# Attention scores in four 32-row tiles of the array, PV summed outside PSUM, operand rows copied SBUF to SBUF

### What does this kernel compute?

```python
def attention(h):                         # one batch, S=2048, D=128, H=16 heads, HD=8
    q, k, v = h @ Wq + bq, h @ Wk + bk, h @ Wv + bv
    q, k = rope(q), rope(k)               # per head
    scores = einsum('bhqd,bhkd->bhqk', q, k) / sqrt(HD)
    return einsum('bhqk,bhkd->bhqd', softmax(scores), v)

h = layernorm(x) * (1 + ca) + sa
x = x + ga * attention(h)
h = layernorm(x) * (1 + cb) + sb
x = x + gb * ffn(h)                       # 8 experts, I=128, each weighted by a routing weight
```

### Which lines change?

Each score is computed as three accumulated matmuls over 24 rows (25 for the exponentials) instead of one over 72 or 75. The rows of one operand hold its three parts for eight channels (`held`), and the other operand holds one part in all three blocks of eight (`moved`), so three passes over its parts make the nine products. Lanes 0 and 1 (rows 0 and 32) carry the exponential scores, for keys of the lower and the upper half, lanes 2 and 3 (rows 64 and 96) the maximum scores. A step has two halves of three passes, each pass four matmuls in four different row tiles and four different banks. The eight banks are four for the exponentials and four for the maxima. PV of a step goes into an exponential bank after its content has been read, ScalarE copies its 128 columns to SBUF, and GpSimd adds the four pieces of a unit. ScalarE takes the two middle banks of a step in one instruction of 1024 columns. Operand rows are copied from the SBUF tiles with the parts; the DRAM scratch is gone, and each head takes 14 copies instead of 6. VectorE does both reductions of a step ahead of its smaller operations.

```diff
-ROWS = BLOCK * SPLITS
-SHIFT_ROW = ROWS
-ROWS_E = ROWS + SPLITS
+LANE = 32
+SHIFT_ROW = BLOCK
+ROWS_E = BLOCK + 1
...
+def exp_bank(k, half, lane):
+
+    return 1 + 2 * half if lane else 2 * ((k + half) % 2)
+
+
+def exp_slot(k, half, lane):
+
+    return 3 * half if half == lane else 1 + (k + half) % 2
+
+
+def key_tile(g, half, lane):
+
+    return NT // 2 * lane + 2 * g + half
+
+
+def context_bank(k, last):
+
+    return SPARE if last and k > LONE else 2 * (k % 2)
...
-        parts = sb("parts", [P, 2, SPLITS, S], BF16)
-        qk_q = sb("qk_q", [P, 2, S], BF16)
-        qk_k = sb("qk_k", [P, 2, S], BF16)
+        parts_q = sb("parts_q", [P, NB, SPLITS, BANK], BF16)
+        parts_k = sb("parts_k", [P, 2, SPLITS, HALF], BF16)
+        held = sb("held", [P, 2, S], BF16)
+        moved = sb("moved", [P, 2, SPLITS * S], BF16)
...
-            def head_rows(h, b):
-
-                rows_of = head_columns(h)
-                qs = split_dram[0, rows_of]
-                ks = split_dram[1, rows_of].rearrange("d j n -> (d j) n")
-                for r in range(SPLITS):
-                    sp.dma_start(qk_q[r * BLOCK:(r + 1) * BLOCK, b, :],
-                                 qs[:, r:r + 1, :].broadcast_to([HD, SPLITS, S])).then_inc(heads[b], 16)
-                    sp.dma_start(qk_k[r * BLOCK:(r + 1) * BLOCK, b, :], ks).then_inc(heads[b], 16)
...
+            def keys_moved(rows_of, b, lane, done):
+
+                src = parts_k[rows_of, lane - 2].rearrange("d j c -> d (j c)")
+                dst = moved[stay(lane), b, 0:SPLITS * HALF]
+                sp.dma_start(dst, src.unsqueeze(1).broadcast_to([HD, SPLITS, SPLITS * HALF])).then_inc(done, 16)
+
+            def keys_held(rows_of, b, lane, done):
+
+                sp.dma_start(held[stay(lane), b, lane * HALF:(lane + 1) * HALF], parts_k[rows_of, lane]).then_inc(done, 16)
+
+            def query_held(rows_of, b, lane, n, done):
+
+                sp.dma_start(held[stay(lane), b, n * BANK:(n + 1) * BANK], parts_q[rows_of, n]).then_inc(done, 16)
+
+            def query_moved(rows_of, b, lane, n, blocks, done):
+
+                size = SPLITS * BANK
+                src = parts_q[rows_of, n:n + blocks].rearrange("d n j c -> d (n j c)")
+                dst = moved[stay(lane), b, n * size:(n + blocks) * size]
+                sp.dma_start(dst, src.unsqueeze(1).broadcast_to([HD, SPLITS, blocks * size])).then_inc(done, 16)
+
+            def max_rows(h, b):
+
+                for lane in (2, 3):
+                    keys_moved(head_columns(h), b, lane, heads_m[b])
+                    for n in range(NB):
+                        query_held(head_columns(h), b, lane, n, heads_m[b])
+
+            def exp_rows(h, b):
+
+                for lane in (0, 1):
+                    keys_held(head_columns(h), b, lane, heads_e[b])
+                    query_moved(head_columns(h), b, lane, 0, NB, heads_e[b])
...
             def pair(p, first=False, last=False):
                 for ul in range(PAIR_UNITS):
+                    if not last or ul < PAIR_UNITS - 1:
+                        shift_rows(PAIR_UNITS * p + ul + 1, ul + 1)
                     if ul == 0 and not first:
                         sp.wait_ge(p_done, 2 * p * NT * NB)
-                        head_rows(2 * p + 1, 1)
+                        max_rows(2 * p + 1, 1)
+                    if ul == 1:
+                        exp_rows(2 * p + 1, 1)
                     if ul == NB and not last:
                         sp.wait_ge(p_done, (2 * p + 1) * NT * NB)
-                        head_rows(2 * p + 2, 0)
-                    if not last or ul < PAIR_UNITS - 1:
-                        shift_rows(PAIR_UNITS * p + ul + 1, ul + 1)
+                        max_rows(2 * p + 2, 0)
+                    if ul == NB + 1 and not last:
+                        exp_rows(2 * p + 2, 0)
...
+            def add_part(unit, e, i):
+
+                pool.wait_ge(ev_done, UNIT * unit + i + 2)
+                if i > 0:
+                    pool.wait_ge(add_ok, ADDS * unit + i)
+                nc.gpsimd.tensor_tensor(acc[:, e, :], acc[:, e, :], pv_part[:, (e + i) % 2, :],
+                                        ALU.add).then_inc(add_ok, 1)
...
+            def evacuate(p, k, issued, bank, first):
+
+                unit, ul, g = PAIR_UNITS * p + k // UNIT, k // UNIT, k % UNIT
+                act.wait_ge(pv_done, issued)
+                if g == 0:
+                    if not first or ul >= 2:
+                        act.wait_ge(ctxT_ok, unit - 1)
+                    out = acc[:, ul % 2, :]
+                else:
+                    if not first or ADDS * ul + g >= 3:
+                        act.wait_ge(add_ok, ADDS * unit + g - 2)
+                    out = pv_part[:, (ul + g - 1) % 2, :]
+                nc.scalar.copy(out, ps[:, bank, 0:P]).then_inc(ev_done, 1)
...
-                    for i in range(NB):
-                        q = NB * k + i
-                        act.wait_ge(s_full, p * PQ + q + 1)
-                        nc.scalar.activation(probs[:, q % PSLOTS, :], ps[:, exp_bank(q, last), :],
-                                             ACT.Exp, scale=SCALE).then_inc(p_done, 1)
+                    done = p * PQ + NB * k
+                    a = exp_bank(k, 0, 0)
+                    act.wait_ge(s_full, done + 1)
+                    nc.scalar.activation(probs[:, NB * k % PSLOTS, :], ps[:, a, :], ACT.Exp,
+                                         scale=SCALE).then_inc(p_done, 1)
+                    c = NB * k % PSLOTS + 1
+                    act.wait_ge(s_full, done + 3)
+                    nc.scalar.activation(probs[:, c:c + 2, :], ps[:, 1 - k % 2:3 - k % 2, :], ACT.Exp,
+                                         scale=SCALE).then_inc(p_done, 2)
+                    act.wait_ge(s_full, done + 4)
+                    nc.scalar.activation(probs[:, c + 2, :], ps[:, 3, :], ACT.Exp, scale=SCALE).then_inc(p_done, 1)
+                    if k > 0:
+                        evacuate(p, k - 1, step, context_bank(k, last), first)
+                    elif not first:
+                        evacuate(p - 1, PAIR - 1, step, context_bank(k, last), False)
...
-                dve.wait_ge(pv_done, UNIT * (unit + 1))
+                dve.wait_ge(add_ok, ADDS * (unit + 1))
                 if used:
                     dve.wait_ge(x1_ok, unit - 1)
-                nc.vector.transpose(ctxT[:, e, :], ps[:, ACC, 0:P]).then_inc(ctxT_ok, 1)
+                nc.vector.transpose(ctxT[:, e, :], acc[:, e, :]).then_inc(ctxT_ok, 1)
...
+                    if not last or mu < PAIR:
+                        reduce_half(PAIR * p + mu, mu, 0)
+                        reduce_half(PAIR * p + mu, mu, 1)
...
-            def score(tile, mu, i):
+            def max_pass(mu, half, g):
 
                 b = mu // NT % 2
-                if i % 2 == 0 and not (isinstance(tile, int) and tile == 0):
-                    pe.wait_ge(m_done, 2 * tile + i // 2 - 1)
-                mm(ps[:, MB + i, :], qk_q[0:ROWS, b, mu % NT * P:(mu % NT + 1) * P],
-                   qk_k[0:ROWS, b, i * BANK:(i + 1) * BANK], start=True, stop=True).then_inc(m_full, 1)
+                for lane in (2, 3):
+                    row = LANE * lane
+                    ins = mm(ps[:, MB + 2 * half + lane - 2, :], held[row:row + BLOCK, b, mu % NT * P:(mu % NT + 1) * P],
+                             lanes_m(b)[row:row + BLOCK, g, half * BANK:(half + 1) * BANK], start=(g == 0), stop=(g == SPLITS - 1))
+                    if g == SPLITS - 1:
+                        ins.then_inc(m_full, 1)
+
+            def pair_free(tile, half):
+                if tile > 0:
+                    pe.wait_ge(m_done, 2 * tile + half - 1)
...
-            def context(p, k, first=False):
-
-                b, g, step = k // NT % 2, k % UNIT, PAIR * p + k
+            def context(p, k, step, bank, last):
+
+                b, g = k // NT % 2, k % UNIT
                 if k % NT == 0:
                     pe.wait_ge(vh_ok, 2 * p + b + 1)
-                if g == 0 and not (first and k == 0):
-                    pe.wait_ge(ctxT_ok, PAIR_UNITS * p + k // UNIT)
-                pe.wait_ge(p_done, NB * (step + 1))
-                for i in range(UNIT):
-                    kt = UNIT * g + i
-                    slot = probs[:, (NB * k + i) % PSLOTS, :].rearrange("p (b c q) -> p c b q", b=TPB, c=TPB)
-                    for cc in range(TPB):
-                        last = mm(ps[32 * cc:32 * cc + 32, ACC, 0:P].rearrange("p (b q) -> p b q", b=TPB),
-                                  v_head[:, b, kt, :], slot[:, cc], start=(kt == 0), stop=(kt == NT - 1))
-                last.then_inc(pv_done, 1)
+                if bank != SPARE:
+                    pe.wait_ge(p_done, NB * step + 1)
+                else:
+                    pe.wait_ge(p_done, NB * step)
+                    if last and k == LONE:
+                        pe.wait_ge(m_done, 2 * H * NT)
+                    else:
```

(144 more changed lines are left out.)

72 lines of the change are left out of this document (24 added, 48 removed).

### What did one profiled run look like?

The page is one execution under the profiler, slowest core; times in us unless marked ns, Lnnn a source line. Parts: engine busy times, 40 slices in busy tenths (PEclk is TensorE's granted clock), DMA queues, the critical chain, the costliest instruction groups (busy, mean ns, idle before and its releaser), DMA issues.

```text
span 898.8 us, 27199 instructions
## 1 busy us (share of the span) xinstructions
PE 866.2 (96%) x10772; PEld 465.8 (52%) x10772; DVE 758.3 (84%) x1146; ACT 573.4 (64%) x1100; POOL 126.2 (14%) x458
## 2 busy tenths in 40 slices
PE   5789999999999999999999999999999999999897
PEld 3334555555555555555555555555555555565464
DVE  6886888888888888888888888888888888868866
ACT  3425777777777777777777777777777777752221
POOL 4632111111111111111111111111111111210000
PEclk9867999999999999999999999999999999999999
DMA  5342010101010101010101010100010100000000
GB/s 173 86 115 66 2 29 2 29 2 29 2 29 2 29 2 29 2 28 2 28 2 29 2 28 2 28 2 28 2 28 2 28 3 2 3 2 0 13 13 24
DMA packets 21054, 20.82 MB, mean 23 GB/s; under 512 B 6054, under 2 KB 17640, under 8 KB 20952
## 3 DMA queue, kind: packets, MB, share of 16 engines
q1 hardware_dynamic: 19796, 18.56, 7.4%
q10 hardware_dynamic: 1156, 0.72, 0.3%
HBM read 14.30 MB, written 4.19 MB: 21 GB/s over the span
## 4 chain that ended last, share of the span: by engine, by line
PE 90%; DVE 5%; issue 1%; ACT 1%; DMA 1%; POOL 1%; SPq 0%; ACTq 0%; POOLq 0%; DVEq 0%
PE ps L1025 29%; PE ps L1066 28%; PE ps L994 25%; PE ps L1112 2%; PE ps L1098 2%; PE ps L1099 2%; PE ps L942 1%; DVE o_sb L878 1%; DVE m_part L685 1%; DMA w_sb<-in_L_attn_Wk_dram 0%; PE ps L951 0%; PE ps L932 0%; ACT hT L500 0%; POOL probs L370 0%; SPq L296 0%
## 5 line engine op out<-in xcount | busy, mean ns | idle before, releaser
L685 DVE TENSOR_REDUCE m_part<-ps 128x1 f32<-128x1024 f32 x512 | 606.9, 1217 | 87.8 <-PE ps L994 87.0
L555 ACT ACTIVATE probs<-ps 128x512 f32<-128x512 f32 x1024 | 529.7, 602 | 213.9 <-PE ps L1066 213.8
L994 PE MATMUL ps<-qk_k,qk_q 72*128 72x512 bf16 x1024 | 393.6, 388 | 3.0 <-DVE m_part L685 2.4
L1066 PE MATMUL ps<-qk_q,qk_k 75*128 75x512 bf16 x1024 | 390.4, 385 | 0.9 <-DMA qk_q<-mTs 0.9
L1025 PE MATMUL ps<-probs,v_head 128*32 128x128 f32 x8192 | 278.4, 277 | 0.0
L1025 PEld LDWEIGHTS ps<-probs,v_head 128*32 128x32 f32 x8192 | 209.1, 110 | 109.5 <-ACT probs L555 79.9
L1066 PEld LDWEIGHTS ps<-qk_q,qk_k 75*128 75x128 bf16 x1024 | 100.2, 98 | 147.6 <-issue 52.4
L994 PEld LDWEIGHTS ps<-qk_k,qk_q 72*128 72x128 bf16 x1024 | 100.9, 99 | 100.3 <-DVE m_part L685 7.4
L411 POOL TENSOR_TENSOR m_split<-m_max,zeros 128x4 bf16<-128x4 f32 x64 | 12.8, 201 | 564.2 <-DVE m_max L693 564.2
L567 ACT ACTIVATE sg<-ps 128x512 f32<-128x512 f32 x32 | 19.0, 597 | 66.1 <-PE ps L1099 66.0
L1112 PEld LDWEIGHTS ps<-wd_sb,hh 128*128 128x128 f32 x256 | 32.8, 191 | 21.6 <-issue 12.8
(11 more groups left out here) (117 smaller groups left out, 252.4 us busy)
## 6 DMA issues: line engine op xcount, KB each, us to landing
qk_q<-qk_split_scratch SPq DMA_DIRECT2D x45, 96.0 KB
qk_k<-qk_split_scratch SPq DMA_DIRECT2D x45, 96.0 KB
qk_q<-mTs SPq DMA_DIRECT2D x256, 0.8 KB
qk_split_scratch<-parts SPq DMA_DIRECT2D x8, 384.0 KB, 3.7
x_sb<-_attn_hidden_states_dram SPq DMA_DIRECT2D x4, 256.0 KB, 4.6
probs<-in_cos_dram SPq DMA_DIRECT2D x4, 256.0 KB, 7.2
probs<-in_sin_dram SPq DMA_DIRECT2D x4, 256.0 KB, 7.9
out_dram<-o_sb SPq DMA_DIRECT2D x4, 256.0 KB, 2.3
```

What stands on the lines that cost most here:

```text
L555: nc.scalar.activation(probs[:, q % PSLOTS, :], ps[:, exp_bank(q, last), :], ACT.Exp, scale=SCALE).then_inc(p_done, 1)
L685: nc.vector.tensor_reduce(m_part[:, mu // UNIT % 2, mu % UNIT, half:half + 1], ps[:, bank:bank + 2, :].rearrange("p a n -> p (a n)"), AX_X ...
L994: mm(ps[:, MB + i, :], qk_q[0:ROWS, b, mu % NT * P:(mu % NT + 1) * P], qk_k[0:ROWS, b, i * BANK:(i + 1) * BANK], start=True, stop=True).th ...
L1066: mm(ps[:, exp_bank(q, last), :], qk_k[0:ROWS_E, b, kt * P:(kt + 1) * P], qk_q[0:ROWS_E, b, j * BANK:(j + 1) * BANK], start=True, stop=Tru ...
```

### How long did it take before?

| | before |
|---|---|
| median of 3 runs (lowest to highest) | 902.43 us (900.86 to 903.54) |
| the profiled execution: its time, its span | 900.6 us, 898.8 us |
| PE busy | 866.2 us (96%) |
| VectorE busy | 758.3 us (84%) |
| ScalarE busy | 573.4 us (64%) |
| GpSimd busy | 126.2 us (14%) |
| chain that ended last: PE, DVE | 90%, 5% |
| granted TensorE clock | 0.98 |
| DMA | 20.82 MB, mean 23 GB/s |

### Faster or slower?

Run time went up by 9.5%.

The kernel after takes 990.17 us (median of 4 runs, 981.44 to 990.45), the kernel before 902.29 us: a ratio of 1.095, 95% interval 1.089 to 1.101. It is slower, and outside the range of the prediction.

What follows compares the result with a forecast made beforehand. The prediction took a 2.65 us loop through PE and ScalarE, just above VectorE's 2.53, to bound the attention step, set at 2.72. Saving 0.14 us over 249 steps, 35 us, gave 868 us, range 838 to 910.

Steps and rivals of the forecast that it cites:

- the larger copies have a head's 43 us to land: Operand-row copies of each head: enlarged by the change, they were given a head's 43 us to land.
- everything else stays as it was: Outside the changed attention steps: the last seven steps, the projections and the feed-forward part were left unchanged.
- The score matmuls: PE's scores in an attention step: six side-by-side groups at 0.22 us, 1.3 us in place of 1.75.
- The rival that I named: Row tiles overlap incompletely: group 0.30 us, not 0.22; loop 2.9 to 2.95, about 918 us; slower overall given 0.20.
- The new step: Attention step: loop 2.65 us, VectorE's own work 2.53; taken as 2.72 because nearly equal loops disturb each other.
- a loop of ScalarE and PE at 2.65 us: Attention step: second score half, ScalarE's start, double and last exponential, PV copy, signal, then the next second half; 2.65 us.
- The sum: Whole kernel: 0.14 us saved on each of 249 attention steps, 35 us, giving 868 us.
- The last head: End of the attention: the last seven steps were left unchanged in the forecast.

### Why was the prediction wrong?

The forecast was 868 us (838 to 910), and the kernel took 990. What failed is one clause, "the larger copies have a head's 43 us to land", and with it the assumption that everything else stays as it was. The main cause of the loss is what stands behind these copies: the small copies with the row maxima wait for them in SyncE's queue, and PE waits for the maxima. With the same operand copies issued in two portions, four steps apart, the kernel took 919.65 us instead of 990.17.

- *The score matmuls.* I expected four row tiles side by side, six groups at 0.22 us instead of eight matmuls at 0.22. This was right: the groups follow each other every 0.22 us. The rival that I named, incomplete overlap with about 918 us, did not occur.
- *The new step.* I expected a loop of ScalarE and PE at 2.65 us and, with VectorE nearly as long, a step of 2.72. Measured where nothing disturbs it: 2.73, against 2.86 before. The loop was right as well: in a kernel with the stalls removed (the query rows read from DRAM, ScalarE's loop written out, another order in the first head), from 300 to 500 us, PE's weight loads wait for ScalarE and ScalarE for PE, while VectorE is idle for 15 us of the 200. The sum has 0.14 x 224 = 31 us of gain for the 14 heads between the first and the last (35 in all). In that kernel they took 614.5 us against 640.6, a gain of 26.
- *The copies of operand rows.* They do land in time; nobody waits for them. I asked only when they are needed, and not what is issued behind them. The small copies with the row maxima go into the same queue, and PE needs them 4.7 to 5.0 us after VectorE has transposed them, in after as in before. In before they never met a long copy: the six copies of a head, 576 KB from DRAM, were through in 4.1 to 4.7 us, which was just before the transpose. In after 672 KB are issued before the transpose and need 13.4 to 14.0 us, so that in 12 of 14 heads PE waits 2.2 to 4.1 us for the maxima. With the copies in two portions, 70.5 us came back; with their 288 KB parts read from DRAM and nothing moved, the kernel took 912.02 us. Whether the maxima in a queue of their own would do as well was not tried.
- *Why the copies are slow.* A packet of 12288 bytes took 1.90 us from SBUF and 0.63 us from DRAM, in the same copy otherwise. Bytes had doubled, from 576 KB to 1.15 MB a head, but the source weighs more: with it changed alone, the stalls behind these copies were gone. Why SBUF is the slower source here is open. Eight packets are under way at a time, in both forms. The Trainium skill, "DMA: Bandwidth & Descriptors", section "Why a DMA increments its semaphore by 16 and not by 1", says that the number of engines is the largest, up to 16, that divides the slowest dimension of both sides. For 8 source partitions and 24 destination rows that is 8, and the trace agrees.
- *The clock.* I left it out. At the gaps PE's clock fell to 1.2 GHz, for 3.4 or 6.8 us each time and 78.5 us in all in the 14 heads, against none before. It is a consequence of the gaps: with the copies in two portions it was 10.2 us. It explains why steps 12 and 13 are long though the maxima have come; they account for 20 of the 63 us that steps 11 to 14 cost. The Trainium skill, "TensorE: Matmul & The Clock Gate", section "HAM oscillation — how this bites in real kernels", describes the same pattern of DMA waits that each leave a slow stretch behind. The trace agrees: the wait of 4.06 us up to 373.5 us had a stretch at the lower clock until 379.7 us.
- *ScalarE's loop.* The sum has no term for it. In before ScalarE's next instruction came 0.25 to 0.28 us after the jump back, and no step was longer for it; in after it came 2.5 to 2.7 us later, in the five jumps that were followed by another round, and ScalarE is part of the loop that sets the pace. Written out, the kernel took 11.6 us less. So the jump is the cause, but why it takes longer in the new loop is open.
- *The first head.* The sum has no term for this either. It took 68.5 us instead of 51.7. GpSimd had waited for the expert weights before as well, 13.2 us; now their copy stood behind the first copies for the second head, GpSimd waited 25.5 us for it, and the maxima of unit 1 stood behind GpSimd. With another order of the same copies the kernel took 22.6 us less.
- *The last head.* I took its last steps, which have no maxima to compute, as unchanged. The last six intervals between step starts took 18.4 us instead of 14.9, in all the kernels with the change.

Copies in two portions, the loop written out and the other order together gave 894.0 us (877.8 to 897.0), 96 us below after and just below before, so these three account for the loss against before; one by one they gave back 70.5, 11.6 and 22.6 us. The best kernel, with the queries read from DRAM, the loop written out and the other order, took 891.15 us, still 23 above the forecast. The start and the part behind the attention make 12 of these, the 14 heads 5 (614.5 us against 640.6 less 31), and the first head about 5, through a stall that the added copies to DRAM caused there. Open is why the start up to the first step stays 6 us longer and the part behind the attention 5 us. The granted clock is lower in both (0.51 from 40 to 80 us in after where before has 0.62; 0.83 where before has 1.00 in the first 20 us behind the attention), but no run isolates it. That instructions come late behind long packets is inferred from the packet records and from the gaps that went with the long packets; it was not tried alone.

### What carries over to other kernels?

When a change moves transfers or makes them larger, look for what is issued behind them in the same queue. Compare the time that the queue takes to drain with the slack of the smallest urgent copy, and not only with the deadline of the large one. Issuing the large copies in two portions instead of one gave back 70 of 88 us here. And when a change makes a new loop set the pace, list what else its engines meet once in a while: a loop's jump, a late packet of instructions, a wait of another engine that stands ahead of something urgent.

### What did the runs show of the hardware?

- In copies from SBUF to SBUF on eight engines, all from the same eight partitions, the median packet of 1024 bytes took 0.141 us, of 2048 bytes 0.295, of 6144 bytes 0.934 and of 12288 bytes 1.90: 6.5 to 7.3 GB/s for a busy engine. Read from DRAM, the 12288 bytes took 0.63 us, and in the kernel before 4096 bytes from DRAM took 0.16 us. Keeping rows in SBUF in place of a DRAM scratch made their copies slower.
- This rate is not fixed: packets of 2048 bytes from SBUF took 0.11 us behind and beside packets from DRAM, and 0.30 us behind packets from SBUF. Why is open.
- Four row tiles of 24 or 25 rows, each with its own bank, sustain four matmuls of 512 columns every 0.22 us, in accumulating passes as well.
- After ScalarE's jump at the end of a loop body the next instruction came 2.5 us later in the kernel after (386.92 to 389.44 us), and 0.26 us later in the kernel before (341.65 to 341.91 us).
